# Weight preparation of a fused SSM and gated-MLP layer: one block per load with float32 transposes in place of four blocks per load with bfloat16 transposes

**Profile.** How to read it: one execution, slowest core, us unless ns; L and a number is a source line. 1 busy time by engine, 2 the same in 40 slices (tenths; PEclk the granted TensorE clock), 3 DMA queues, 4 the chain that set the end, 5 groups by cost and what they waited for, 6 DMA issues and landing times.

```text
span 1855.5 us, 18614 instructions; the slowest of 8 cores (1843.2 to 1855.5 us)
## 1 busy us (share of the span) xinstructions
PE 1448.5 (78%) x6832; PEld 719.8 (39%) x6832; DVE 374.5 (20%) x612; ACT 378.7 (20%) x535; POOL 70.5 (4%) x133
## 2 busy tenths in 40 slices
PE   2393583752935556999997999996999997999993
PEld 1243342332422244444443444443444443444441
DVE  2202021030004564221104112104211104121003
ACT  2203314123142354111002111002111002111001
POOL 0000000000000000000011000010000010000110
PEclk9995685875958966999997999997999997999996
DMA  2605726337250001222222222222222222222121
GB/s 68 159 1 175 153 68 173 88 114 177 50 136 24 1 1 40 74 80 74 74 74 84 76 80 74 74 74 85 75 76 78 74 72 82 80 74 78 48 74 51
DMA packets 84008, 149.06 MB, mean 80 GB/s; under 512 B 32208, under 2 KB 33232, under 8 KB 82896
## 3 DMA queue, kind: packets, MB, share of 16 engines
q1 hardware_dynamic: 36304, 82.86, 14.5%
q0 software_dynamic: 16320, 46.15, 10.2%
q10 hardware_dynamic: 31296, 18.88, 3.4%
HBM read 133.17 MB, written 27.26 MB: 86 GB/s over the span
## 4 chain that ended last, share of the span: by engine, by line
PE 66%; DMA 11%; ACT 9%; DVE 8%; issue 5%; ACTq 1%; DVEq 0%; SPq 0%; POOLq 0%; POOL 0%
PE pp L642 36%; PE pp L680 14%; PE pp L446 5%; PE pp L468 4%; DMA wbufd<-wdT_s 3%; DMA wdT_s<-stgw 3%; ACT stg L282 2%; DMA utok<-u_pre 2%; PE pp L277 2%; DVE stat L224 2%; PE pp L410 2%; ACT t2b L561 1%; DVE res L693 1%; DVE usum L558 1%; PE pp L219 1%
## 5 line engine op out<-in xcount | busy, mean ns | idle before, releaser
L642 PE MATMUL pp<-x1hi,wbufg 128*128 128x512 bf16 x768 | 294.7, 384 | 4.8 <-DMA wbufg<-wgT_s 4.8
L680 PE MATMUL pp<-hh_hi,wbufd 128*128 128x512 bf16 x768 | 290.8, 379 | 6.5 <-DMA wbufd<-wdT_s 4.6
L642 PE MATMUL pp<-x1lo,wbufg 128*128 128x512 bf16 x768 | 294.4, 383 | 0.0
L642 PE MATMUL pp<-x1hi,wbufu 128*128 128x512 bf16 x768 | 291.1, 379 | 0.0
L642 PE MATMUL pp<-x1lo,wbufu 128*128 128x512 bf16 x768 | 291.1, 379 | 0.0
L680 PE MATMUL pp<-hh_lo,wbufd 128*128 128x512 bf16 x768 | 290.9, 379 | 0.0
L652 DVE TENSOR_TENSOR hhf<-g_sb,pp 128x512 f32<-128x512 f32 x96 | 66.0, 688 | 453.6 <-PE pp L642 453.6
L658 ACT ACTIVATE hh_hi<-hhf 128x512 bf16<-128x512 f32 x96 | 60.4, 629 | 344.7 <-DVE hhf L652 344.7
L277 PE MATMUL pp<-idbf,cvgu 128*128 128x128 bf16 x384 | 48.3, 307 | 95.0 <-ACT stg L282 95.0
L680 PEld LDWEIGHTS pp<-hh_hi,wbufd 128*128 128x128 bf16 x768 | 74.8, 97 | 120.7 <-issue 39.9
L219 PE MATMUL pp<-id,res 128*128 128x128 f32 x256 | 58.7, 395 | 78.1 <-DVE res L693 34.3
(11 more groups left out here) (72 smaller groups left out, 1210.1 us busy)
## 6 DMA issues: line engine op xcount, KB each, us to landing
wbufg<-wgT_s SPq DMA_DIRECT2D x96, 256.0 KB, 2.6
wbufu<-wuT_s SPq DMA_DIRECT2D x96, 256.0 KB, 2.6
wbufd<-wdT_s POOLq DMA_DIRECT2D x96, 256.0 KB, 2.9
natwd<-wd SPq DMA_DIRECT2D x8, 1536.0 KB, 8.3
utok<-u_pre SPq DMA_DIRECT2D x16, 512.0 KB, 4.6
utok<-u_main SPq DMA_DIRECT2D x16, 512.0 KB, 4.5
out<-x1tok POOLq DMA_DIRECT2D x16, 512.0 KB, 2.9
cvgu<-wg POOLq DMA_DIRECT2D x6, 1024.0 KB, 13.1
```

The lines of the kernel that those rows point to most:

```text
L642: lambda e: e.matmul(o, l, r, start=st_, stop=sp_)))(
L680: lambda e: e.matmul(o, l, r, start=st_, stop=sp_)))(
```

**Old kernel.**

| what | value |
|---|---|
| median time | 1857.31 us |
| the profiled execution's own time | 1857.17 us |
| span of its slowest core (core 6) | 1855.5 us |
| spans of all cores | 1843.2 to 1855.5 us |
| PE (TensorE) busy | 1448.5 us, 78% |
| ACT (ScalarE) busy | 378.7 us, 20% |
| DVE (VectorE) busy | 374.5 us, 20% |
| POOL (GpSimd) busy | 70.5 us, 4% |
| PE share of the chain of waits | 66% |
| DMA share of the chain of waits | 11% |
| ACT share of the chain of waits | 9% |

**Computes.**

```python
def attn(u, Wl, bl, Wb, Wc, Dp):
    lam = jax.nn.sigmoid(jnp.einsum('btd,nd->btn', u, Wl) + bl)
    Bu = jnp.einsum('btd,nd->btn', u, Wb)
    def step(h, inp):
        lam_t, bu_t = inp
        h = lam_t * h + bu_t
        return (h, h)
    _, H = jax.lax.scan(step, h0, (swap(lam), swap(Bu)))
    return jnp.einsum('btn,dn->btd', swap(H), Wc) + u * Dp

def ffn(x, w_gate, w_up, w_down):          # weights are int32 / 127
    gate = jnp.einsum('bsd,hd->bsh', x, wg)
    up = jnp.einsum('bsd,hd->bsh', x, wu)
    return jnp.einsum('bsh,dh->bsd', jax.nn.silu(gate) * up, wd)

x = layernorm(x + attn(x, ...))
x = layernorm(x + ffn(x, ...))
```

**Patch.** The w_gate and w_up items hold one block of 128 rows instead of four. All weight loads are now GpSimd DMAs that cast int32 to float32; the separate ACT cast of w_down is gone. The transposes run on float32 with the float32 identity, four of them (512 float32 columns, one PSUM bank) per copy, and the copy to the bf16 staging buffer does the rounding. So there are two copies of 512 columns where there was one of 1024. w_gate/w_up items use PSUM banks 2 and 3, as w_down does, in turn by block; before they used banks 0 and 1 in turn by load. The w_down input has one float32 buffer. The order of the items is w_down, six blocks, w_down, six blocks in each quarter; before it was w_down, two loads of four blocks, w_down, one load of four blocks.

```diff
-            for hc4 in range(HC // 4):
-                gu_items.append(("gu4", w_src, w_dst, hc4 * 4))
+            for hc in range(HC):
+                gu_items.append(("gu1", w_src, w_dst, hc))
...
-        for i in range(NST):
-            prep_items.append(wd_items[2 * i])
-            prep_items.extend(gu_items[3 * i:3 * i + 2])
-            prep_items.append(wd_items[2 * i + 1])
-            prep_items.append(gu_items[3 * i + 2])
+        for i in range(8):
+            prep_items.append(wd_items[i])
+            prep_items.extend(gu_items[6 * i:6 * i + 6])
...
-                    sl = (hc0 // 4) % 2
+                    sl = hc % 2
                     sc.step("gpsimd", (lambda d, s: (lambda e: e.dma_start(out=d, in_=s)))(
-                        cv_gu[sl].rearrange("p (c j) -> p c j", j=D),
-                        w_src[hc0 * P:(hc0 + 4) * P, :].rearrange(
-                            "(c p) j -> p c j", p=P)),
+                        cv_gu[sl][:, :], w_src[hc * P:(hc + 1) * P, :]),
                         writes=[("cvgu", sl)], sem=f"qp{sl}", n=16)
-                    for q in range(4):
-                        hc = hc0 + q
-                        for dc in range(DC):
-                            sc.step("tensor", (lambda o, s: (lambda e: e.transpose(o, s, idbf[:, :])))(
-                                ps[sl][:, dc * 64:(dc + 1) * 64].bitcast(BF16),
-                                cv_gu[sl][:, (q * DC + dc) * P:(q * DC + dc) * P + P]),
-                                reads=[("cvgu", sl), "idbf"], writes=[("pb", sl)],
-                                lazy=(dc < DC - 1))
+                    for wave in range(2):
+                        for q in range(4):
+                            dc = wave * 4 + q
+                            sc.step("tensor", (lambda o, s: (lambda e: e.transpose(o, s, id32[:, :])))(
+                                ps[2 + sl][:, q * P:(q + 1) * P],
+                                cv_gu[sl][:, dc * P:(dc + 1) * P]),
+                                reads=[("cvgu", sl), "id32"], writes=[("pb", 2 + sl)],
+                                lazy=(q < 3))
                         sc.step("scalar", (lambda o, s: (lambda e: e.copy(out=o, in_=s)))(
-                            stg[sl][:, q * D:(q + 1) * D],
-                            ps[sl][:, 0:512].bitcast(BF16)),
-                            reads=[("pb", sl)], writes=[("stg", sl, q)])
+                            stg[sl][:, wave * 512:(wave + 1) * 512],
+                            ps[2 + sl][:, 0:512]),
+                            reads=[("pb", 2 + sl)], writes=[("stg", sl, wave)])
                     sc.step("scalar", (lambda d, s: (lambda e: e.dma_start(out=d, in_=s)))(
-                        w_dst[hc0:hc0 + 4, :, :].rearrange("h p j -> p h j"),
-                        stg[sl].rearrange("p (h j) -> p h j", h=4)),
-                        reads=[("stg", sl, q2) for q2 in range(4)],
+                        w_dst[hc, :, :], stg[sl][:, :]),
+                        reads=[("stg", sl, 0), ("stg", sl, 1)],
                         sem=f"qps{sl}", n=16)
...
-                    sc.step("sync", (lambda d, s: (lambda e: e.dma_start(out=d, in_=s)))(
-                        nat_wd[:, :], wd_h[dc * P:(dc + 1) * P, :]),
-                        writes=["natwd"], sem=f"qx{dc % 2}", n=16)
-                    sc.step("scalar", (lambda d, s: (lambda e: e.copy(out=d, in_=s)))(
-                        cv_wd[sl][:, :], nat_wd[:, :]),
-                        reads=["natwd"], writes=[("cvwd", sl)]),
+                    sc.step("gpsimd", (lambda d, s: (lambda e: e.dma_start(out=d, in_=s)))(
+                        cv_wd[0][:, :], wd_h[dc * P:(dc + 1) * P, :]),
+                        writes=["cvwd"], sem=f"qx{sl}", n=16)
...
-                    for basehc in range(0, HC, 8):
-                        for k in range(8):
+                    for basehc in range(0, HC, 4):
+                        for k in range(4):
                             hc = basehc + k
-                            sc.step("tensor", (lambda o, s: (lambda e: e.transpose(o, s, idbf[:, :])))(
-                                ps[2 + sl][:, k * 64:(k + 1) * 64].bitcast(BF16),
-                                cv_wd[sl][:, hc * P:(hc + 1) * P]),
-                                reads=[("cvwd", sl), "idbf"], writes=[("pb", 2 + sl)],
-                                lazy=(k < 7))
+                            sc.step("tensor", (lambda o, s: (lambda e: e.transpose(o, s, id32[:, :])))(
+                                ps[2 + sl][:, k * P:(k + 1) * P],
+                                cv_wd[0][:, hc * P:(hc + 1) * P]),
+                                reads=["cvwd", "id32"], writes=[("pb", 2 + sl)],
+                                lazy=(k < 3))
                         ssl = (dc + basehc // 8) % 2
...
+                        if basehc % 8 == 4:
+                            b8 = basehc - 4
+                            sc.step("scalar", (lambda d, s: (lambda e: e.dma_start(out=d, in_=s)))(
+                                wdT_s[b8:b8 + 8, :, dc * P:(dc + 1) * P].rearrange(
+                                    "h p j -> p h j"),
+                                stgw[ssl][:, :].rearrange("p (h j) -> p h j", h=8)),
+                                reads=[("stgw", ssl, 0), ("stgw", ssl, 1)],
+                                sem=f"qpw{ssl}", n=16)
...
-                cv_gu=[PE2(nc.sbuf_tensor(f"cvgu{k}", [P, 4 * D], BF16)) for k in range(2)],
-                nat_wd=PE2(nc.sbuf_tensor("natwd", [P, HID], I32)),
-                cv_wd=[PE2(nc.sbuf_tensor(f"cvwd{k}", [P, HID], BF16)) for k in range(2)],
-                stg=[PE2(nc.sbuf_tensor(f"stg{k}", [P, 4 * D], BF16)) for k in range(2)],
+                cv_gu=[PE2(nc.sbuf_tensor(f"cvgu{k}", [P, D], F32)) for k in range(2)],
+                cv_wd=[PE2(nc.sbuf_tensor(f"cvwd{k}", [P, HID], F32))],
+                stg=[PE2(nc.sbuf_tensor(f"stg{k}", [P, D], BF16)) for k in range(2)],
```

More of the change, by code:

```diff
@@ L265, in emit_prep @@
             for it in items:
-                if it[0] == "gu4":
-                    _, w_src, w_dst, hc0 = it
-                    sl = (hc0 // 4) % 2
+                if it[0] == "gu1":
+                    _, w_src, w_dst, hc = it
+                    sl = hc % 2
                     sc.step("gpsimd", (lambda d, s: (lambda e: e.dma_start(out=d, in_=s)))(
-                        cv_gu[sl].rearrange("p (c j) -> p c j", j=D),
-                        w_src[hc0 * P:(hc0 + 4) * P, :].rearrange(
-                            "(c p) j -> p c j", p=P)),
+                        cv_gu[sl][:, :], w_src[hc * P:(hc + 1) * P, :]),
@@ L293, in emit_prep @@
                     sl = dc % 2
-                    nat_wd = bufs["nat_wd"]
-                    sc.step("sync", (lambda d, s: (lambda e: e.dma_start(out=d, in_=s)))(
-                        nat_wd[:, :], wd_h[dc * P:(dc + 1) * P, :]),
-                        writes=["natwd"], sem=f"qx{dc % 2}", n=16)
-                    sc.step("scalar", (lambda d, s: (lambda e: e.copy(out=d, in_=s)))(
-                        cv_wd[sl][:, :], nat_wd[:, :]),
-                        reads=["natwd"], writes=[("cvwd", sl)]),
+                    sc.step("gpsimd", (lambda d, s: (lambda e: e.dma_start(out=d, in_=s)))(
+                        cv_wd[0][:, :], wd_h[dc * P:(dc + 1) * P, :]),
+                        writes=["cvwd"], sem=f"qx{sl}", n=16)
@@ L310, in emit_prep @@
                         ssl = (dc + basehc // 8) % 2
                         sc.step("scalar", (lambda o, s: (lambda e: e.copy(out=o, in_=s)))(
[L312 to L318, removed]
+                            stgw[ssl][:, (basehc % 8) // 4 * 512:((basehc % 8) // 4 + 1) * 512],
@@ new lines, in emit_prep @@
+                            ps[2 + sl][:, 0:512]),
+                            reads=[("pb", 2 + sl)], writes=[("stgw", ssl, (basehc % 8) // 4)])
+                        if basehc % 8 == 4:
[6 more added lines that the diff above has]
+                                sem=f"qpw{ssl}", n=16)
```

**Predicted.** Taken as the bound: four weight-preparation stretches, each over 50 us, that TensorE must finish before its next projection, with nothing overlapping. Terms -5 + 30 + 43 + 12 + 5 = +85 us gave 1942 us, range 1895 to 1980.

**Effect.** Change in run time: +3.3%.

The changed kernel takes 1918.89 us (median), beside 1856.47 us for the kernel before in runs on the same chips. The ratio is 1.0333, with a 95% interval of 1.0321 to 1.0344: 62 us lost. In some executions, whatever the kernel, part of the cores runs at a lower clock and the time is longer: the medians hold these too, the ratios leave them out. The profiled execution has a span of 1915.7 us on its slowest core, core 5.

The account below looks back on a forecast made before the run.

Parts of the forecast that it names:

- A w_gate or w_up block costs 2.9 us for 2.26, +30 us: 48 w_gate and w_up blocks in weight preparation: alternating banks hide one eviction of two, 2.9 us for 2.26, +30 us.
- Loads held by two small buffers, +43 us: w_gate and w_up loads start only when the block two back is transposed; 16 pairs cost 8.5 us for 5.8, +43.
- The second w_down load of a stretch, +12 us: In each preparation stretch it is issued behind the sixth block's load; about 3 us shows, four times, +12 us.
- small stores queued behind the w_down stores, +5 us: In weight preparation, small stores queued behind the strided w_down stores add perhaps 5 us.
- The w_down part, about -5 us: Eight w_down blocks: six 1.9 us waves, no 2.75 us cast, about 5 us of 7.7 us store wait left; -5 us.
- The way in which it would not be slower: Smaller loads land in about 3 us and hide, cast and store wait vanish: +30 - 22 - 5, about 1860 us.

**Why the prediction was right, and where its terms were off.**

The forecast was 1942 us in a range of 1895 to 1980, slower by over 2%. Measured: 1918.89, ratio 1.0333. It was right in direction and in its two main causes; the loss was 62 us, not 85.

The main cause of the measured loss is double. In w_gate and w_up, float32 transposes in two waves with two copies cost more TensorE and ACT time in a chain without slack; and blocks of a quarter of the size, with still two buffers on either side, leave too little in flight to cover a transfer of 5 us. With six input and six staging buffers the changed kernel takes 1878.3 us: depth is worth 41 us (1.0333 - 1.0114 = 0.0219 of 1856.5). With bf16 blocks besides, it takes 1836.5: the float32 form is worth 42 us. Against these stands the w_down part, which alone makes the kernel before 27 us faster (1828.2 us).

As a ledger of steps from the kernel before to the changed one: w_down part -27, one block per load but deep buffers and bf16 +6, float32 form +42, two shallow buffers +41, together +62. Each step is the difference of two measured kernels, so the sum must close, and another order divides it otherwise. With two staging buffers the float32 form is worth only 22 us (1893.6 to 1916.3, both with six input buffers), and on top of the small blocks the w_down part is worth only 4 us (1921.8 to 1918.9).

Term by term:

- **A w_gate or w_up block costs 2.9 us for 2.26, +30 us.** The form was right: one of two copies is hidden by the alternating banks. A block that waits for no load takes 3.05 us, which gives 48 x 0.79 = 38 us, and the run with and without float32 measured 42. The wave was taken as half of a run of eight transposes of 1.95 us; four alone take 1.09, since of the 1.94 us of eight only 0.85 are added by the second four. This is the smaller mis-sizing.
- **Loads held by two small buffers, +43 us.** The mechanism was right: a load lands in 5.0 us, TensorE waits for it from the third block on, 46.4 us in all. But the prediction named the input side only. With the input side alone made deep (six input buffers, two staging buffers) the kernel took 1916.3 us, at most 3 us less: the loads were no longer waited for, and ACT waited 52.4 us for the stores of the same blocks. With both sides deep 41 us came free.
- **The second w_down load of a stretch, +12 us, and small stores queued behind the w_down stores, +5 us.** Neither showed: TensorE waited 2.2 us for w_down loads in all, and ACT for no store.
- **The w_down part, about -5 us.** This term was mis-sized most. It took the wait for a w_down store, 7.7 us a block before, as a property of that strided store and kept 5 us of it. The store itself lands in 2.4 us in the changed kernel, and no wait is left of 49.6 us. It was slow before because of what had been issued a few microseconds ahead of it. In the first block of each stretch this was a 1.5 MB load of the next w_down block on SyncE, twice with 1 MB of u: those stores took 5.6 to 10.2 us, and the waits make 23.3 us. In two of the second blocks it was a 1 MB cast load and a 1 MB store of w_gate or w_up (8.3 and 8.9 us; waits of 13.0), in a third both kinds (15.0 us; 13.25). With the small blocks alone the waits of the first blocks stayed (22.5 us) and 8.0 were left of the others. The rows give an estimate of the whole term: 8 casts of 2.75 us and the waits of 49.6 come off, six waves of 1.91 for three turns of 2.26 add 37, about -34. Of these 27 were measured with the w_down part alone; two waits of 2.8 and 3.8 us, of a second wave for a copy of the scan's result that ACT has to do first, are about the rest.
- **The way in which it would not be slower** asked for small loads that land in about 3 us and hide. They land in 5. Its other half, a store wait that vanishes, did come true. It had -22 and -5 us for the w_down part, which is the measured 27, but by luck: the vanished wait and the longer waves were not in that sum.

Taken from the rows of the changed kernel the terms are about -34 (w_down), +38 (blocks), +46 (waits for their loads), +2 and 0, which makes +52 for the forecast +85; some 10 of the measured 62 us are not assigned. The gain of w_down was forecast 29 us too small, and 15 us were forecast that did not show; the blocks and their load waits were 11 us too cheap, which took part of that back.

The Trainium skill, DMA: Bandwidth & Descriptors, section Anatomy of one DMA — SWDGE (gpsimd) path, gives a fit of about 2.0 us plus bytes / 436 GB/s for one transfer; an estimate by it for 512 KB is 3.2 us. By that figure the loads would nearly have hidden behind the 3.05 us of one block. The trace has 5.2 and 4.9 us for these loads with eight cores and stores at work beside them, and that measurement decides. The shape of the rule, a part that does not shrink with the size, cannot be separated from contention by the runs here.

What stays open: whether the w_down part gains only 4 us beside small blocks for the reason that the traces suggest (19 us less of store waits to win, 6 us more of load waits afterwards); what the wider spacing of the w_down stores, 3.8 us for 2.3, did by itself; and how the 42 us of float32 divide between the transposes, the second copy and the doubled bytes written into SBUF. Staging buffers made deep without the input buffers were not tried.

**What to carry to other kernels.**

When a transfer is cut into smaller ones, ask whether the buffers still cover the time of one transfer, on the load side and on the store side alike: here two were too few for blocks of a quarter of the size, and six and six were enough. To deepen one side alone can show nothing, since the wait only moves across the stage. Before a wait for a store is booked as the store's own price, look at what was issued on any queue in the microseconds ahead of it: here a prefetch that nobody needed yet, or a large load of another matrix, made a 2.4 us store take 5.6 to 15. A DMA moved to another engine also moves what that engine issues behind it. A change that loses overall can hold a half that wins; run the halves alone.

**What the runs showed of the hardware that was not expected.**

The price of a float32 wave goes with TensorE's clock. Timeline of the changed kernel on TensorE: the first row comes right behind a projection, the second in the loading of u, the third right behind the last projection:

```profile
134.80 1.91 PE L404 MATMUL pp<-id,utok 128*128 128x128 f32 x16
...
142.09 1.94 PE L404 MATMUL pp<-id,utok 128*128 128x128 f32 x8 [1.24 <-ACT u_hiF L416]
...
554.81 0.60 PE L296 MATMUL pp<-id,cvwd 128*128 128x128 f32 x4
```

Sixteen float32 transposes in 1.91 us with a granted clock of 1.00 (2.4 GHz), behind a projection without a gap; eight in 1.94 us with 0.50 after some microseconds of waits; a w_down wave in 0.60 us at 1.00, where it takes 1.09 at 0.50 in the preparation. So at the lower level a wave costs 0.49 us more. The stretch of preparation that comes right behind a projection has 1.00 for its first two waves, with a wait of 3.8 us between them, and 0.50 from the third on (559.9 to 565 us).

Around 60 us both traces record a granted clock of 1.00 (59.75 to 61.70 before, 59 to 64 after), but eight transposes take 1.96 us there and sixteen 3.65, as they do at 0.50. The record of the clock and the time of the transposes do not agree at that place. The prediction took its 1.95 us for eight from the loading of u at 149 us, where the granted clock is 0.50 as in the preparation, and so it fits.

With six input buffers alone the first stretch took 71.31 us at 179 GB/s, and with six staging buffers besides 59.44 us at 216 GB/s: 179 GB/s was what the shallow buffers let through, not what the DMA engines could do.
